# Attention rounds of one layer on Trainium2: pairs of maxima and exponentials, and work moved between ScalarE, VectorE and GpSimd

## The diff under test

The four score rounds of a step are spaced evenly, and each is issued together with one max round, matmul by matmul in turn, on four different row strips (`pair_round`). The maxima run two rounds ahead: rounds 2 and 3 of batch b+1, then 0 and 1 of batch b+2. Stacks (and x transposed) have buffers for four batches in place of two. Stacks are made by two rounds of TensorE with K = 32 instead of four with K = 128, and ScalarE copies all of them out of PSUM; VectorE copied half of them before. The hi/lo split of q and k is done by VectorE from an SBUF copy which ScalarE makes. The heads come out in one round instead of two, and the output goes by a ScalarE copy to `y_att`, which GpSimd adds to x. The routing's root is a power on GpSimd instead of a ScalarE Sqrt. Small routing results share a part of bank 0 of `ps_scores[1]` with the transposed x and the maxima and are copied to SBUF (`lc`). The pipeline runs from step -4 to NB + 4 instead of -2 to NB + 3. The core of the diff, new lines only, in order GpSimd, ScalarE, VectorE, TensorE:

```diff
+                def add_to_x(b):
+                    pool.wait_ge(a.y, b + 1)
+                    pool.sem_inc(s_turns, 1)
+                    pair = bass.ds(2 * b, QT)
+                    pool.tensor_tensor(x[:, pair, :], x[:, pair, :], y_att[:], ALU.add).then_inc(a.x, 1)
+                def root(r):
+                    pool.wait_ge(e.var, VAR_STEPS * r + VAR_STEPS - 1)
+                    pool.tensor_tensor(root_now[:], var[:], minus_half[:], ALU.pow).then_inc(e.var, 1)
+                def step(b, i, k):
+                    if live(b - 2):
+                        add_to_x(b - 2)
+                        if e:
+                            root(b - 2)
+                    if e and live(b - 5):
+                        for j in range(QT):
+                            scatter(b - 5, i, (k - 5) % 2, j)
...
+                def copy_stacks(n, i, k):
+                    act.wait_ge(a.stack_ps, 2 * n + i + 1)
+                    nc.scalar.activation(qk_stack[:, k, :, 2 * i + 1, :], ps_k, ACT.Identity,
+                                         bias=ones_rows[:, 0:1]).then_inc(a.stack, 1)
+                    nc.scalar.activation(qk_stack[:, k, :, 2 * i, :], ps_work[:], ACT.Identity,
+                                         bias=ones_rows[:, 0:1]).then_inc(a.stack, 1)
...
+                def copy_y(b):
+                    act.wait_ge(a.y_ps, b + 1)
+                    if later(b):
+                        act.wait_ge(a.x, b)
+                    nc.scalar.copy(y_att[:], ps_work[:, 1, :].rearrange("p (t d) -> p t d", t=QT)
+                                   ).then_inc(a.y, 1)
...
+                def step(b, k):
+                    if live(b - 2):
+                        copy_oT(b - 2)
+                    if live(b):
+                        exp(b, 0)
+                    if live(b + 2):
+                        copy_stacks(b + 2, 0, (k + 2) % SPAN)
+                    if live(b - 1):
+                        copy_pv(b - 1)
+                    if live(b - 2):
+                        copy_y(b - 2)
+                    if live(b):
+                        exp(b, 1)
+                    if live(b + 2):
+                        copy_stacks(b + 2, 1, (k + 2) % SPAN)
+                    if live(b + 4):
+                        copy_xnT(b + 4, k)
+                    if live(b):
+                        exp(b, 2)
+                    if live(b + 1):
+                        copy_negmaxT(b + 1)
+                    if e and (live(b - 3) or live(b - 4)):
+                        copy_lc(b)
+                    if live(b + 3):
+                        copy_qk(b + 3)
+                    if live(b + 1):
+                        copy_v(b + 1, (k + 1) % 2)
                     if e and live(b - 3):
                         route_exp(b - 3)
                     if live(b):
...
+                        exp(b, 3)
                     if e and live(b - 2):
                         copy_xrT(b - 2)
...
+                def split_qk(n):
+                    dve.wait_ge(a.qk, n + 1)
+                    if later(n):
+                        dve.wait_ge(a.stack_ps, 2 * n)
+                    nc.vector.tensor_copy(qk_hi[:], qk[:]).then_inc(a.qk_split, 1)
+                    dve.wait_ge(a.qk_split, 2 * n + 1)
+                    nc.vector.tensor_tensor(qk_lo[:], qk[:], qk_hi[:].bitcast(F32), ALU.subtract
+                                            ).then_inc(a.qk_split, 1)
...
+                        o[:, par].rearrange("p t (h e) -> p t h e", e=HD), ps_heads[:, :, :, 0:HD],
+                        rden[:].unsqueeze(3).to_broadcast([P, QT, H, HD]), ALU.mult).then_inc(a.o, 1)
...
+                def step(b, k):
+                    if live(b + 1):
+                        row_max(b + 1, 2)
                     if e and live(b - 4):
...
+                        compare(b - 4)
+                    if live(b + 4):
+                        if live(b + 3):
+                            dve.wait_ge(a.xnT_ps, b + 4)
+                        norm(b + 4)
+                    if live(b + 1):
+                        row_max(b + 1, 3)
+                        split_negmax(b + 1)
+                    if e and live(b - 4):
+                        choose(b - 4, k % 2)
+                    if e and live(b - 2):
+                        variance(b - 2)
+                    if live(b + 2):
+                        row_max(b + 2, 0)
                     if e and live(b - 2):
                         route_norm(b - 2)
...
+                    if e and live(b - 5):
+                        stage_rows(b - 5, (k + 1) % 2)
+                    if e and live(b - 3):
+                        route_z(b - 3)
+                    if live(b + 2):
+                        row_max(b + 2, 1)
                     if live(b - 1):
...
+                        normalise(b - 1, (k - 1) % 2)
+                    if live(b + 3):
+                        split_qk(b + 3)
+                    if e and live(b - 4):
+                        place(b - 4)
...
+                def bank_0_free(b, slot):
+                    if slot == 0 and live(b + 1):
+                        pe.wait_ge(a.max, 8 * b + 13)
+                    if slot == 1 and live(b + 1):
+                        pe.wait_ge(a.max, 8 * b + 15)
+                    if slot == 2 and live(b + 2):
+                        pe.wait_ge(a.max, 8 * b + 17)
+                    elif slot == 2 and live(b + 1):
+                        pe.wait_ge(a.max, 8 * b + 15)
+                    if slot == 3 and live(b + 2):
+                        pe.wait_ge(a.max, 8 * b + 19)
+                    bank_0_read(b, slot)
+                def bank_0_read(b, slot):
+                    if slot == 0 and e and live(b - 3):
+                        pe.wait_ge(e.xnT, b - 2)
+                    if slot == 1 and live(b + 2):
+                        pe.wait_ge(a.stack, 4 * b + 9)
+                    if slot == 2 and live(b + 2):
+                        pe.wait_ge(a.stack, 4 * b + 11)
+                    if slot == 3 and live(b + 1):
+                        pe.wait_ge(a.negmaxT, b + 2)
+                    if slot == 3 and e and (live(b - 3) or live(b - 4)):
+                        pe.wait_ge(e.lc, b - 2)
...
+                def stack_round(n, i, free):
+                    wait(free)
+                    pe.wait_ge(a.qk_split, 2 * n + 2)
+                    bank_0_free(n - 2, i)
+                    for what in range(2):
+                        for kind, part in enumerate((qk_hi, qk_lo)):
+                            for odd, ps in enumerate((ps_work, ps_k)):
+                                g = 2 * i + odd
+                                strip = slice(g * ROWS, (g + 1) * ROWS)
+                                last = mm(ps[:, what, :], sel[strip, 2 * what + kind, g, :], part[strip, what, :],
+                                          start=(kind == 0), stop=(kind == 1))
                     last.then_inc(a.stack_ps, 1)
...
+                    return a.stack, 4 * n + 2 * i + 2
...
+                def pair_round(b, u, k):
+                    n, r, kn = (b + 1, u ^ 2, (k + 1) % SPAN) if u < 2 else (b + 2, u ^ 2, (k + 2) % SPAN)
+                    maxima, scores = ps_scores[1], ps_scores[0]
+                    if live(n):
+                        if r == 0:
+                            pe.wait_ge(a.stack, 4 * n + 4)
+                        if r or later(n):
+                            pe.wait_ge(a.max, 8 * n + 2 * r)
+                        mask_wide(maxima, causal[:], window, 1)
+                    if live(b):
+                        if u == 0:
+                            pe.wait_ge(a.negmax_rows, 16 * HG * (b + 1))
+                        if u or later(b):
+                            pe.wait_ge(a.exp, 4 * b + u)
+                        mask_wide(scores, window_kq[:, 0, :], window_kq, 0)
+                        mask_near(scores, window_kq[:, 0, :])
+                    if live(n):
+                        bank_0_read(b, u)
+                        mask_near(maxima, causal[:])
+                    def strip(g, rows):
+                        return slice(g * ROWS, g * ROWS + rows)
+                    for j in range(G):
+                        wide, near = (1 + j // 2, slice((j % 2) * S, (j % 2) * S + S)), slice(j * P, (j + 1) * P)
+                        if live(n):
+                            at = strip(r, SPLIT)
+                            to_max = mm(maxima[:, wide[0], wide[1]], q_stack[at, kn, j, P:S], k_stack[at, kn, j, :],
+                                        start=False, stop=True, skip_group_check=True)
+                        if live(b):
+                            at = strip(u, SPLIT + NEG_MAX_ROWS)
+                            to_exp = mm(scores[:, wide[0], wide[1]], k_stack[at, k, j, 0:P], q_stack[at, k, j, :],
+                                        start=False, stop=True, skip_group_check=True)
+                        if live(n):
+                            at = strip(r ^ 1, SPLIT)
```

(138 more changed lines are left out.)

389 lines of the change are left out of this document (114 added, 275 removed).

## The program it belongs to

```python
# x: 32 batches x 256 tokens x 128, float32
x = x + attn_a(layernorm(x))     # 16 heads of 8, causal, biases, mixed cross and shifted scores
x = x + ffn(layernorm(x))        # 8 experts of width 512, the best 2 per token, GELU gate
x = x + attn_b(layernorm(x))     # 16 heads of 8, causal within a window of 128 tokens
x = x + ffn(layernorm(x))
...
scores = jnp.einsum('bhqd,bhkd->bhqk', q, k) * scale + mask
attn = jax.nn.softmax(scores, axis=-1)
y = jnp.einsum('bhqk,bhkd->bqhd', attn, v).reshape(B, S, D) @ Wo.T
```

## The kernel as it stood

| | before |
|---|---|
| median of 3 runs | 2578.18 us |
| profiled execution: its own time / span | 2576.92 / 2573.9 us |
| TensorE matmul busy | 2215.4 us (86%) |
| VectorE busy | 1766.6 us (69%) |
| ScalarE busy | 1318.2 us (51%) |
| GpSimd busy | 722.0 us (28%) |
| mean granted TensorE clock | 0.938 of full speed |

### One profiled run, no edit

One profiled execution on the slowest core, in us unless ns is written; L12 is line 12 of the kernel. 1 busy time (PEld: TensorE's weight loads), 2 busy tenths in 40 slices (PEclk: granted clock), 3 DMA queues, 4 the chain that ended last, 5 costly groups with the idle time before them and its releaser, 6 DMA issues.

```text
span 2573.9 us, 58100 instructions
## 1 busy us (share of the span) xinstructions
PE 2215.4 (86%) x19238; PEld 1632.5 (63%) x19238; DVE 1766.6 (69%) x5065; ACT 1318.2 (51%) x2156; POOL 722.0 (28%) x735
## 2 busy tenths in 40 slices
PE   3999999999899499999559999999999984999991
PEld 2555555555555399999535555555555544999991
DVE  4467677777776577777655677777677766777773
ACT  1455555555554356666314555555555553666660
POOL 0001111111111346666510111111111113666664
PEclk9999999999998599999759999999999996999995
DMA  3000000000000167776610000000000004677667
GB/s 92 2 7 14 10 14 12 11 13 10 14 14 11 55 226 233 230 227 229 185 43 3 11 10 13 10 14 13 10 13 10 15 15 132 233 232 231 226 227 204
DMA packets 127770, 210.63 MB, mean 82 GB/s; under 512 B 16599, under 2 KB 98136, under 8 KB 127320
## 3 DMA queue, kind: packets, MB, share of 16 engines
q1 hardware_dynamic: 110040, 172.74, 21.0%
q0 software_dynamic: 17408, 35.95, 4.1%
q10 hardware_dynamic: 256, 1.07, 0.2%
HBM read 167.49 MB, written 42.24 MB: 81 GB/s over the span
## 4 chain that ended last, share of the span: by engine, by line
PE 38%; DVE 22%; issue 21%; POOL 13%; DMA 2%; DVEq 1%; SPq 1%; ACT 1%; POOLq 0%; ACTq 0%
POOL y_by_token L561 9%; DVE negmax L939 7%; PE ps_scores L1300 5%; PE ps_scores L1333 4%; PE ps_scores L1305 4%; POOL probs L556 3%; DVE negmax L937 3%; PE ps_scores L1350 3%; PE ps_scores L1335 2%; PE ps_work L1290 2%; PE ps_scores L1309 2%; PE ps_work L1242 2%; PE ps_o L1371 1%; PE ps_scores L1262 1%; PE ps_scores L1352 1%
## 5 line engine op out<-in xcount | busy, mean ns | idle before, releaser
L532 POOL DMA_INDIRECT x_by_slot<-rows,slot_now x256 | 247.2, 966 | 1491.3 <-DVE rows L1087 1429.1
L637 ACT ACTIVATE probs<-ps_scores 128x1536 f32<-128x1536 f32 x256 | 372.0, 1453 | 84.9 <-PE ps_scores L1352 84.3
L561 POOL DMA_INDIRECT y_by_token<-probs,y_row x288 | 338.8, 1176 | 164.6 <-POOL probs L556 117.2
L601 ACT ACTIVATE gelu<-ps_scores,w 128x256 f32<-128x256 f32 x576 | 242.0, 471 | 245.5 <-PE ps_scores L1176 244.4
L836 DVE SCALAR_TENSOR_TENSOR probs<-ps_scores,w,gelu 128x256 f32<-128x256 f32 x576 | 252.3, 479 | 154.1 <-ACT gelu L601 154.0
L937 DVE TENSOR_REDUCE negmax<-ps_scores 128x4 f32<-128x512 f32 x256 | 177.1, 692 | 258.3 <-PE ps_scores L1335 258.2
L1174 PE MATMUL ps_scores<-moe_hi 128*128 128x256 f32 x1152 | 350.5, 304 | 4.0 <-DVE moe_lo L859 4.0
L1176 PE MATMUL ps_scores<-moe_hi,moe_lo 128*128 128x256 f32 x1152 | 326.5, 283 | 0.0
L1175 PE MATMUL ps_scores<-moe_lo,moe_hi 128*128 128x256 f32 x1152 | 326.2, 283 | 0.0
L939 DVE TENSOR_REDUCE negmax<-ps_scores 128x4 f32<-128x1024 f32 x256 | 310.9, 1215 | 0.0
L1185 PE MATMUL ps_scores<-w,probs 128*128 128x128 f32 x2304 | 304.5, 275 | 2.0 <-DVE probs L836 2.0
(11 more groups left out here) (205 smaller groups left out, 4582.6 us busy)
## 6 DMA issues: line engine op xcount, KB each, us to landing
w<-in_experts SPq DMA_DIRECT2D x144, 836.0 KB, 4.3
x_slots<-x_by_slot SPq DMA_DIRECT2D x144, 130.0 KB, 4.3
w<-y_by_token SPq DMA_DIRECT2D x64, 256.0 KB, 3.8
y_by_token<-probs,y_row POOLq DMA_INDIRECT x288, 3.2
q_stack<-negmaxT SPq DMA_DIRECT2D x256, 8.0 KB
x_by_slot<-rows,slot_now POOLq DMA_INDIRECT x256, 2.3
out<-x SPq DMA_DIRECT2D x4, 1024.0 KB, 9.7
x_by_slot<-in_no_rows ACTq DMA_DIRECT2D x8, 130.0 KB, 3.4
```

What stands on the lines that cost most here:

```text
L532: pool.indirect_dma_start(out=x_by_slot, in_=rows[:, par, j, c, :], in_offset=None, out_offset=bass.IndirectOffsetOnAxis(ap=slot_now[:, pa ...
L561: pool.indirect_dma_start(out=y_by_token, in_=y[:, par, s_, :], in_offset=None, out_offset=bass.IndirectOffsetOnAxis(ap=y_row[:, par, s_:s ...
L637: nc.scalar.activation(probs[:, u % 2, :], scores, ACT.Exp).then_inc(a.exp, 1)
```

## Expected

TensorE was taken to bound both attention stages. Savings of 1.3, 0.9 and 0.5 us make 2.7 a step, 167 us over about 62 steps; 2578 - 167 + 15 gives about 2425 us, between 2320 and 2530.

## On the chip

The kernel now needs 7.5% less time.

The changed kernel takes 2386.53 us (median of 4 runs, 2378.12 to 2390.05) against 2578.18 us: 0.925 of the time before, 95% interval 0.922 to 0.928. The profiled execution has a span of 2382.2 us at a mean granted clock of 0.902.

The account below looks back on a forecast made before the run.

Parts of the forecast that it names:

- TensorE bounds both attention stages, and the gain is there: Both attention stages, the only parts changed: TensorE busy 23.1 of 25.0 us a step in the second, other engines below that.
- A pair costs 2.5 us in place of 2.84, so four pairs save 1.3 us: TensorE's score and max rounds, each step: joining two rounds removes one change on either side, saving 1.3 us over four pairs.
- Even spacing takes 0.5 us off the idle time: TensorE's waits in an attention step: other work behind each pair covers exponential and maxima, taking 0.5 of 1.9 us idle.
- The prediction's own counter-argument: Attention stages: banks freed late, small rounds served first, four slots each wait about 1 us; about 2600 us, slower chance 0.09.
- Fewer and narrower stack rounds, one heads round and unsplit products save 0.9 us: TensorE's smaller rounds in each attention step: fewer changes between groups, with unsplit products with v, save 0.9 us.
- The deeper pipeline takes back 15 us: Pipeline of the attention stages: three more short steps a stage cost about 15 us in total.
- Moved work (VectorE to ScalarE and GpSimd): Each attention step: VectorE loses some 1.9 us; ScalarE gains two 0.75 us copies, loses two 1.28 us table loads.

## Afterwards

### Why the prediction was right, and where its steps were off

**The main cause of the measured outcome.** TensorE bounded the attention stages, and the change cuts its work from 22.7 to 17.8 us in a step at full clock. The larger part, 3.0 us, comes from letting a max round and a score round (a "pair") run through TensorE at the same time: they use four different strips of 32 rows and stand side by side with all masks ahead of them. Two rounds took 2.84 us and a pair takes 2.06. Taken apart into two rounds in the same place, with all the rest of the change kept, the kernel took 2638.1 us, against 2386.5 as changed and 2578.2 before. With order and counts kept but both rounds on the same two strips it took 2551.8 us. The other 1.9 us come with the rest of the change, 1.1 of them from the stack rounds. In time, a step of the second stage at full clock takes 24.8 us before, 23.0 with the pairs taken apart and 20.7 as changed; in the first stage 24.3, 21.8 and 19.1.

**"TensorE bounds both attention stages, and the gain is there": right.** Time fell from 2578.2 to 2386.5 us where 2425 was forecast. The two stages together became 230 us shorter, and TensorE's busy time went from 23.1 to 18.1 us a step on average over 300 us of the second stage.

**"A pair costs 2.5 us in place of 2.84, so four pairs save 1.3 us": the step that was most mis-sized.** The estimate took away only changes between groups and left all sixteen matmuls their own time. They overlap completely: sixteen take the 0.66 us that eight took. Masks and the change to the matmuls take 1.40 us in place of 1.52. Four pairs save 3.1 us of TensorE's work. The timeline before hinted at it:

```profile
1405.33 0.43 PE L1352 MATMUL ps_scores<-q_stack,k_stack 26*128 26x128 f32 x2
1405.55 0.28 PE L1350 MATMUL ps_scores<-q_stack,k_stack 26*128 26x256 f32 x1
```

The first wide matmul of a round started at 1405.33 us, the near ones (L1352), on another strip, started with it, and the second wide one (L1350), on the strip of the first, started 0.22 us later. The Trainium skill, page "TensorE: Matmul & The Clock Gate", section "Part 3: Packing small matmuls — row/col tiling", says that matmuls on different 32-row groups run at the same time and start about 4 ns apart. The trace agrees with starts 0.01 us apart.

**"Even spacing takes 0.5 us off the idle time": wrong.** TensorE's idle time rose from 1.9 to 3.3 us a step. Part is the loop's turn. In an undisturbed step 2.8 us remain, against some 2.1 before: 0.46 and 0.76 us for ScalarE's copies of y and of the transposed output before the stack rounds, 0.99 us for the copied stacks before the third pair, 0.43 and 0.16 us for maxima that must leave their bank. The prediction's own counter-argument, that ScalarE serves these small copies first and each of the four slots then waits about 1 us, was thus right in part: such waits exist, but only one pair waits as long, and none for an exponential.

**"Fewer and narrower stack rounds, one heads round and unsplit products save 0.9 us": half of what came.** With the pairs taken apart, which leaves this part of the change, TensorE is busy for 20.8 us of a step against 22.7 before, so it saves 1.9 us. The stack rounds alone went from about 2.4 to 1.3 us a step. With 128 rows again a round takes 1.12 us instead of 0.66 and a step 0.65 us more, but the kernel took the same 2385.4 us, as the granted clock of its first stage was higher (0.97 against 0.87).

**"The deeper pipeline takes back 15 us": low.** What lies outside the two stretches of exponentials grew by 38 us: the first exponential comes 11 us later, the gap between the stages grew by 17 and the tail by 9.5. No run shows how much of this is the deeper pipeline.

**The cost that the prediction missed.** The loop body is four steps long instead of two, and at each of its four jumps back in a stage an engine stands for about 3 us, with TensorE at the lower clock for a while around it. With the attention stages written out without a loop the kernel took 2310.1 us, so the loop costs 76 us of the gain.

**Luck in the number.** The pairs and the smaller rounds gave 2.8 us a step more than forecast; the idle time (0.8 us more in an undisturbed step instead of 0.5 less), the loop and the time outside the stages took most of that back. A step was forecast at 25.0 - 2.7 = 22.3 us, and 20.9 to 21.0 were measured on average, loop included. (The 25.0 counts 12 steps for 49 exponentials, which are 12.25; steps in the middle of the stage took 24.8.) The way and the place of the gain were foreseen; that 2425 lies within 39 us of the time is in part errors that cancelled.

**Moved work (VectorE to ScalarE and GpSimd) and even spacing as gains by themselves: not separated.** The kernel that keeps all but the pairs is 2% slower in total than the one before, though its steps at full clock are 1.8 us (second stage) and 2.5 us (first stage) shorter; in the second stage that equals the smaller work of TensorE, while its idle time, about 2.1 us, is as before. It loses more than that to its clock, 0.80 and 0.89 over the two stages where the kernel before had 0.95 and 0.99, and to the loop's turns. Neither the addition on GpSimd nor the distance of two rounds was tried alone. The distance is what gives a pair four different strips (rounds u and u^2), as the code shows.

### What to carry to other kernels

Where matmuls have K of 32 or less, look for independent ones on the other row strips and put them side by side with nothing of full height in between: here a second batch of matmuls of the same length cost TensorE nothing measurable. Their order within the batch wasn't important, the strips were. A longer unrolled loop body can cost some us at each jump; compare step by step, and try the straight form. Compare steps at the same granted clock as well as totals: a total alone made a part of this change that saves 1.8 us a step look like a loss.

### What the runs showed of the hardware that was not expected

- Matmuls on other strips pass those that stand ahead of them: with eight max matmuls issued first, the first score matmul started 0.03 us after the first max matmul, and the sixteen took 0.69 us, against 0.66 in turn. On shared strips they took 1.15 us.
- Each jump back of the four-step loop goes with a stall of about 3 us, on TensorE in the first stage and on VectorE in the second. Around one in the first stage TensorE had three stretches of 10.2 us at 1.2 GHz, the first of them ahead of the stall; around one in the second stage a single one of 6.8 us. Without the loop the first stage's clock was 0.95 in place of 0.87 and the kernel 76 us faster.
- The lower clock doesn't need such a stall. With the pairs taken apart TensorE ran at 1.2 GHz from 327.0 to 347.5 us; from 336 to 346 us it was busy for 9.73 us of 10, and none of its waits from 320 to 370 us was longer than 0.8 us.
- Each loss on TensorE cost more than its size, with a lower clock beside it: a pair 0.49 us longer should cost 125 us and cost 165, a pair 0.77 us longer should cost 197 and cost 252. Slower stack rounds cost nothing in all, as the first stage ran at 0.97 of full clock. Why that variant keeps its clock and the others lose it is open.
